# A two-layer perceiver step on one core: the stages around the main pass of the second cross attention are reordered, and the last experts come out one by one

## The chip, the cores and the metric

One program runs on one core of a Trainium2 chip. A core has a matrix engine (TensorE, PE in the profile, with PEld for its weight loads), three engines for elementwise work (VectorE = DVE, ScalarE = ACT, GpSimd = POOL) and a queue engine (SyncE = SP) that issues most transfers. Each runs its own list of instructions in order and waits on semaphores for the others. SBUF is the on-chip memory, PSUM (`bank[0]` to `bank[7]`, 512 f32 columns each) is what TensorE writes. The metric is the device time of one execution in microseconds, the median of several runs.

## The reference

64 rows of 128 pass through six operations, each with a layer norm ahead and a residual around it. `ctx` has 6272 rows (49 tiles of 128).

```python
x = x + xattn0(ctx, LN(x))   # one head of 128: softmax(q k^T / sqrt(128)) v, projections in and out
x = x + attn0(LN(x))         # 8 heads over the 64 rows, gamma and beta, v of 8 x 128 columns
x = x + ffn0(LN(x))          # 16 heads, rotary, causal; LN; 2 of 8 experts (one matrix each), softmaxed gates; LN
x = x + xattn1(ctx, LN(x))   # 16 heads of 64 over ctx: softmax(q k^T / sqrt(128)) v, projection
x = x + attn1(LN(x))         # linear attention, elu + 1, 16 heads of 8, sigmoid gate per head
x = x + moe1(LN(x))          # 2 of 8 experts, 128 -> 256 -> 128 with gelu; LN of xt + o per expert, weighted sum
```

## The kernel before, in words

Everything is one function, `build`, which writes out by hand the list of each engine; there is no scheduler. `sig(name)` is a semaphore, `after(step)` a wait for a named step of VectorE or TensorE, `own(ins)` makes VectorE wait for its own instruction. f16 matmuls are used in pairs of high and low halves (`_hi`, `_lo`), so that the result keeps f32 accuracy.

- Start. SP loads `ctx` in six chunks of 8 tiles and one of 1. TensorE transposes a chunk, ScalarE writes its high half (`ctxT_hi`), VectorE the low half (`ctxT_lo`, `split_lo`) and the maximum of a first, rough score (`scores1_hi`, `cm1`). GpSimd makes `ctx_lo`.
- First attention. From all maxima comes one shift per query (`max1`, `max1_row`, `shift1`). `scores1(b)` starts a bank with the shift and adds 24 small matmuls, ScalarE takes two exponentials of the bank (`P_hi` in f16, `p1` in f32), VectorE the low half `P_lo` and a running sum `acc`, and `weighted1` sums over the context. `den1` is the denominator, `y1` the projected result, `x1` the new rows. `wvg` and `bvg` are sums of weights that the second operation needs.
- Middle. The second and third operations are chains of small steps, one engine after another. Between them TensorE folds weights for the main pass (`fold4`, copied by ScalarE in `fold_copy`) and runs `busy(n, b)`: n matmuls of 512 columns whose results are not read.
- Main pass (the fourth operation). 1024 query columns in 8 groups, 50 positions: `scores4`, VectorE adds the shift (`shifted`), ScalarE takes two exponentials (`exponentials`), GpSimd makes the low half, `weighted_hi` and `weighted_lo` sum. Strips (`strip_scores`, `strip_max`) find the next group's maxima meanwhile, in two banks in turn, so a strip waits for the maximum of the one before the last. `queries4(j)` are ScalarE's copies of the queries.
- Tail. The fifth operation is a chain like those in the middle. In the sixth, the hidden layer (`h6`, `hz6`), then four pairs of experts: the bias and the residual (`dup`) are put into PSUM, 32 f32 passes add the second matrix, then statistics, the scaling `o6b`, the weights `wf6` and four last sums into `out6`; `x6` is stored.

## Time and profile before

| | |
|---|---|
| median of 3 runs | 264.89 us (264.27 to 266.43) |
| profiled execution | 266.57 us, its span 264.8 us |
| busy in the span | PE 254.0, DVE 190.2, ACT 164.5, POOL 129.6 us |
| main pass | about 78 to 238 us of the span |
| granted TensorE clock, mean | 1.0 |

Rows are from the profiled execution. In a timeline a row is one or several instructions of the same form; a bracket at its end says how long the engine was idle before it and which instruction released it. "x4" with f32 operands means passes: an f32 matmul shows two.

### The profile page before, as it was taken

How to read it: one execution, taken by the hardware profiler on the slowest of the kernel's cores; microseconds unless marked ns; L12 is line 12 of the kernel's file. 1: busy time of each engine (PE TensorE's matmuls, PEld its weight loads, DVE VectorE, ACT ScalarE, POOL GpSimd, SP SyncE). 2: the span in 40 equal slices, each digit the busy share in tenths (PEclk: the TensorE clock that was granted, in tenths of full speed). 3: DMA queues.
4: the chain of work that ended last, by engine and by line, in shares of the span. 5: the costliest groups of instructions: out<-in, count | busy, mean ns of one | idle time of the engine just before them, and what ended most of it. 6: DMA issues, size and time to landing. Idle time of an engine off the chain costs nothing.

```text
span 264.8 us, 7752 instructions
## 1 busy us (share of the span) xinstructions
PE 254.0 (96%) x3329; PEld 208.4 (79%) x3329; DVE 190.2 (72%) x429; ACT 164.5 (62%) x317; POOL 129.6 (49%) x82
## 2 busy tenths in 40 slices
PE   7998999999997999999999999999999999999995
PEld 7755955555665999999999998999999999984393
DVE  4497964445389898788968889968888964555434
ACT  2787744356487576665756876756665757784430
POOL 0386000101004676666687997966665766740020
PEclk9999999999999999999999999999999999999999
DMA  6990497000000000000000000000000000000000
GB/s 189 407 268 8 136 414 225 0 2 0 0 0 2 2 1 2 2 2 2 2 0 4 4 2 2 0 4 2 2 2 0 2 4 2 2 2 0 1 2 5
DMA packets 4236, 11.34 MB, mean 43 GB/s; under 512 B 917, under 2 KB 1573, under 8 KB 3946
## 3 DMA queue, kind: packets, MB, share of 16 engines
q1 hardware_dynamic: 3912, 10.58, 11.8%
q8 instruction: 26, 0.43, 0.7%
q10 hardware_dynamic: 290, 0.27, 0.4%
q14 instruction: 8, 0.07, 0.1%
HBM read 10.82 MB, written 0.03 MB: 41 GB/s over the span
## 4 chain that ended last, share of the span: by engine, by line
PE 82%; DVE 10%; ACT 4%; DMA 2%; issue 1%; SPq 0%; ACTq 0%
PE bank L1126 12%; PE bank L1457 8%; PE bank L1500 8%; PE bank L1459 8%; PE bank L1458 8%; PE bank L1485 8%; PE bank L1487 7%; PE bank L1418 7%; DVE ctxT_lo L460 2%; DMA ctx<-in_ctx 2%; PE bank L1521 2%; DVE bank L678 1%; ACT ctx L1071 1%; DVE cm L481 1%; DVE cm L644 1%
## 5 line engine op out<-in xcount | busy, mean ns | idle before, releaser
L889 POOL TENSOR_TENSOR prob<-prob 128x1024 f16<-128x1024 f32 (+1 forms) x50 | 102.1, 2043 | 41.8 <-ACT prob L1047 41.7
L1045 ACT ACTIVATE prob<-bank 128x512 f16<-128x512 f32 (+1 forms) x100 | 59.2, 592 | 48.7 <-DVE bank L678 47.3
L678 DVE TENSOR_TENSOR bank<-bank,shift 128x512 f32<-128x512 f32 x96 | 66.3, 699 | 25.4 <-PE bank L1459 24.2
L1457 PE MATMUL bank<-qk_hi,ctxT_hi 128*128 128x128 f16 x388 | 69.9, 220 | 0.1
L1459 PE MATMUL bank<-qk_hi,ctxT_lo 128*128 128x128 f16 x388 | 69.9, 220 | 0.0
L1458 PE MATMUL bank<-qk_lo,ctxT_hi 128*128 128x128 f16 x388 | 69.8, 219 | 0.0
L644 DVE TENSOR_REDUCE cm<-bank 128x1 f32<-128x512 f32 (+1 forms) x96 | 58.6, 648 | 2.1 <-PE bank L1418 2.0
L1047 ACT ACTIVATE prob<-bank 128x512 f32<-128x512 f32 (+1 forms) x100 | 59.6, 596 | 0.0
L1485 PE MATMUL bank<-ctx_hi,prob 128*128 128x129 f16 x392 | 49.8, 220 | 0.3 <-ACT prob L1045 0.3
L1487 PE MATMUL bank<-ctx_lo,prob 128*128 128x128 f16 x392 | 49.7, 219 | 0.0
L1487 PEld LDWEIGHTS bank<-ctx_lo,prob 128*128 128x128 f16 x392 | 38.4, 98 | 4.5
L1458 PEld LDWEIGHTS bank<-qk_lo,ctxT_hi 128*128 128x128 f16 x388 | 37.9, 98 | 4.5
L1485 PEld LDWEIGHTS bank<-ctx_hi,prob 128*128 128x128 f16 x392 | 38.3, 98 | 1.0 <-issue 0.5
L1457 PEld LDWEIGHTS bank<-qk_hi,ctxT_hi 128*128 128x128 f16 x388 | 37.9, 98 | 0.7 <-issue 0.5
L1459 PEld LDWEIGHTS bank<-qk_hi,ctxT_lo 128*128 128x128 f16 x388 | 37.9, 98 | 0.0
L1418 PE MATMUL bank<-ctxT_hi,qk_hi 128*128 128x512 f16 (+1 forms) x96 | 34.6, 366 | 1.3 <-DVE cm L644 1.0
L1500 PE MATMUL bank<-ctx_hi,prob 128*128 128x129 f16 x392 | 31.2, 220 | 0.3 <-DVE prob L689 0.3
L1126 PE MATMUL bank<-ctxT_hi,ident 128*128 128x512 f16 x100 | 27.8, 382 | 0.0
L1500 PEld LDWEIGHTS bank<-ctx_hi,prob 128*128 128x128 f16 x392 | 24.9, 98 | 0.8 <-DVE prob L689 0.4
L1126 PEld LDWEIGHTS bank<-ctxT_hi,ident 128*128 128x128 f16 x100 | 8.0, 97 | 9.6 <-issue 3.2
L922 ACT ACTIVATE roots<-mv,eps 64x1 f32<-64x1 f32 x8 | 2.4, 295 | 15.8 <-DVE mv L418 15.8
L865 POOL TENSOR_TENSOR xfb<-xf,wide 64x128 f32<-64x128 f32 x1 | 0.5, 481 | 23.7 <-DVE xf L563 23.7
(386 smaller groups left out, 372.3 us busy)
## 6 DMA issues: line engine op xcount, KB each, us to landing
w<-in_ctx SPq DMA_DIRECT2D x4, 512.0 KB, 8.4
w<-in_w SPq DMA_DIRECT2D x2, 1024.0 KB
ctx<-in_ctx SPq DMA_DIRECT2D x2, 512.0 KB, 6.0
wv<-in_L_attn_Wv SPq DMA_DIRECT2D x1, 512.0 KB, 11.9
w<-in_w SPq DMA_DIRECT2D x2, 256.0 KB, 8.0
ew<-in_ew SPq DMA_DIRECT2D x1, 512.0 KB
w<-in_wq4n SPq DMA_DIRECT2D x1, 512.0 KB, 4.1
w<-in_wk4t SPq DMA_DIRECT2D x1, 512.0 KB, 5.4
```

What stands on the lines that cost most here:

```text
L644: v.reduce_max(dst, bank[6 + n % 2][:, 0:width], AX).then_inc(sig("strip_max"), 1)
L678: v.tensor_tensor(o, o, over(shift4[:, g % 4, :], 4), ALU.add).then_inc(sig("shifted4"), 1)
L889: g.tensor_tensor(pl4[:, s, 0:width], P[:, s, 0:width], ph4[:, s, 0:width], ALU.subtract).then_inc(sig("prob4_lo"), 1)
L1045: a.activation(ph4[:, s, at], bank[2 * s + j][:, 0:width], ACT.Exp, scale=SOFT).then_inc(sig("prob4_hi"), 1)
L1047: a.activation(P[:, s, at], bank[2 * s + j][:, 0:width], ACT.Exp, scale=SOFT).then_inc(sig("prob4"), 1)
L1126: return mm(o, lhsT, rhs, start=True, stop=True)
L1457: mm(o, ctxT_hi[:, tile, :], qk_hi[:, at], start=(i == 0), stop=False)
L1458: mm(o, ctxT_hi[:, tile, :], qk_lo[:, at], start=False, stop=False)
L1459: ins = mm(o, ctxT_lo[:, tile, :], qk_hi[:, at], start=False, stop=(i == len(tiles) - 1))
L1485: mm(o[:, 0:D + 1], ph4[:, s, a:a + 128], ctx_hi1[:, tile, 0:D + 1], start=(kind == "block" and b == 0 and (g % 2 == 0 or g == GROUPS - 1) ...
L1487: ins = mm(o[:, 0:D], ph4[:, s, a:a + 128], ctx_lo[:, tile, :], start=False, stop=False)
L1500: ins = mm(sums4(p, t)[:, 0:D + 1], pl4[:, s, a:a + 128], ctx_hi1[:, tile, 0:D + 1], start=False, stop=(kind == "rest" and (i == len(todo) ...
```

## The change

Six groups of edits; the order inside the main pass stays.

- Start: chunk 0 is loaded as two DMAs; the first query key `qk1` is made ahead of the first transposes; dummies on `up16` are 4, 4 and 6 in place of 14; ScalarE makes the high halves of `ctx` later than those of the transposes (`HI_AFTER`), and loads the exponential's table at the beginning; chunks 4 to 6 land in other buffers, so that the weights `w4` can be loaded after `qk1_ps`, and the later weights wait for `y1`.
- First attention: `scores1(0)` to `scores1(3)` run ahead of the shift, which `shifted1(b)` adds as a last matmul; the weighted sums come after all scores; VectorE adds to `acc` one bank later and folds it to 128 columns; `bvg` is summed behind `UT`.
- Second and third operation: `q2` ahead of `k2`; fewer dummies; the scores `s3` in two banks; the weights `wf3` in two halves; a table load behind the expert copies; fewer dummies before `xn4`'s transpose and `fold4(17)` behind it.
- First block of the main pass: TensorE adds the shift to position 0 (`shiftcols` against a scaled identity, `ident_up`), VectorE's `shifted` begins with position 1, and VectorE in place of ScalarE copies queries 128 to 639.
- Last block: the two last low halves in pieces of 512, `weighted_lo(LAST - 1)` ahead of `weighted_hi(LAST)`.
- Tail: fewer dummies before `xt6`; the residual as f16 halves; each expert pair's 4 matmuls in one go in a bank of its own; statistics, scaling and weights for each as it comes.

```diff
...
+        SCORES1 = (1, 6, 3, 5, 0, 2, 4)
+        HI_AFTER = ((0,), (), (1,), (2,), (), (3,), (4, 5, 6))
...
+                for j in range(0, n, 4 if c == 0 else n):
+                    m = min(4 if c == 0 else n, n - j)
+                    sp.dma_start(chunk[c][:, j:j + m, :], view[:, CHUNK * c + j:CHUNK * c + j + m, :]).then_inc(
+                        sig(f"ctx_loaded{c}" + ("b" if j else "")), 16)
...
-            sp.wait_ge(sig("scores1"), 4)
+            sp.wait_ge(*after("qk1_ps"))
...
+            sp.wait_ge(*after("y1"))
...
-                if b == 0:
...
+                if b == 2:
...
+                elif b > 2:
+                    own(v.tensor_tensor(acc[:, 0, 0:512], acc[:, 0, 0:512], p1[:, b - 1, :], ALU.add))
+            own(v.tensor_tensor(acc[:, 0, 0:256], acc[:, 0, 0:256], acc[:, 0, 256:512], ALU.add))
+            v.tensor_tensor(acc[:, 0, 0:128], acc[:, 0, 0:128], acc[:, 0, 128:256], ALU.add).then_inc(step("acc1"), 1)
+            dve.wait_ge(*after("u1"))
+            v.tensor_copy(UT[:], bank[7][:, 0:64]).then_inc(step("UT"), 1)
+            dve.wait_ge(sig("rows_loaded"), 16)
+            v.reduce_sum(bvg[:], row("L0_attn_bv").rearrange("p (e j) -> p e j", j=8), AX).then_inc(sig("wvg"), 1)
             dve.wait_ge(*after("den1"))
             own(v.reciprocal(rden1[:], bank[1][0:64, 0:1]))
-            dve.wait_ge(*after("u1"))
-            v.tensor_copy(UT[:], bank[7][:, 0:64]).then_inc(step("UT"), 1)
...
+                dve.wait_ge(*after(f"{name}_ps"))
+                sview = bank[S3_BANKS[half]][:, 0:256].rearrange("p (h t) -> p h t", t=64)
+                own(v.reduce_max(mx3[:, at], sview, AX))
+                v.tensor_tensor(s3v[:, at], sview, each(mx3[:, at], 64), ALU.subtract).then_inc(step(name), 1)
...
+                v.tensor_tensor(wf3[:, at], over(k("fold"), 2), each(w4_3[:, at], 64), ALU.mult).then_inc(sig("wf3"), 1)
...
+            dve.wait_ge(sig("qk4_ps"), 2)
+            later = bank[QUERY_BANKS[1]][:, 0:QUERIES[1][1] - QUERIES[1][0]]
+            v.tensor_scalar(qk_hi[:, slice(*QUERIES[1])], later, QK_UP, None, ALU.mult).then_inc(sig("qk4_hi"), 1)
             shift_rows(0)
+            v.tensor_scalar(qk32[:, slice(*QUERIES[1])], later, QK_UP, None, ALU.mult).then_inc(sig("qk4_32"), 1)
 
             for n, (kind, g, b) in enumerate(POSITIONS):
                 if kind == "block" and b == 0:
                     dve.wait_ge(sig("strip_max"), strip_number(g, STRIPS) + 1)
-                shifted(n)
-                strips_done(n)
+                if n == 1:
+                    shifted(n)
+                    strips_done(0)
+                elif n > 1:
+                    shifted(n)
+                if n:
+                    strips_done(n)
...
+            own(v.tensor_copy(xt6_hl[:, 0, :], xt6[:]))
+            v.tensor_tensor(xt6_hl[:, 1, :], xt6[:], xt6_hl[:, 0, :], ALU.subtract).then_inc(step("xt6_hl"), 1)
...
+                dve.wait_ge(sig("o6_ps"), e + 1)
                 own(v.bn_stats(st6[:, e, :], zv[e]))
-                ins = v.bn_aggr(mv6[:, e, :], st6[:, e, :])
-            ins.then_inc(step("mv6e"), 1)
-            dve.wait_ge(*after("mv6e"))
-            for e in range(4):
-                ins = v.scalar_tensor_tensor(o6b[:, e, :], zv[e], mv6[:, e, 0:1],
-                                             lng6[:, 128 * e:128 * e + 128], ALU.subtract, ALU.mult)
-            ins.then_inc(step("o6b"), 1)
-            dve.wait_ge(sig("root6e"), 1)
-            own(v.reciprocal(ve6[:, 1, :], ve6[:, 0, :]))
-            own(v.tensor_tensor(w4_6[:, 2, :], ve6[:, 1, :], w4_6[:, 1, :], ALU.mult))
-            v.tensor_tensor(wf6, over(k("fold"), 4), each(w4_6[:, 2, :], 64), ALU.mult).then_inc(step("wf6"), 1)
+                v.bn_aggr(mv6[:, e, :], st6[:, e, :]).then_inc(sig("var6"), 1)
+                dve.wait_ge(sig("var6"), e + 1)
+                v.scalar_tensor_tensor(o6b[:, e, :], zv[e], mv6[:, e, 0:1], lng6[:, 128 * e:128 * e + 128],
+                                       ALU.subtract, ALU.mult).then_inc(sig("o6b"), 1)
+                if e:
+                    dve.wait_ge(sig("root6e"), e)
+                    v.reciprocal(ve6[:, 1, e - 1:e], ve6[:, 0, e - 1:e]).then_inc(sig("rstd6"), 1)
+            dve.wait_ge(sig("root6e"), 4)
+            dve.wait_ge(sig("fw6"), 4)
+            own(v.reciprocal(ve6[:, 1, 3:4], ve6[:, 0, 3:4]))
+            v.tensor_scalar(wf6[:, 3, :], wf6[:, 3, :], ve6[:, 1, 3:4], None, ALU.mult).then_inc(sig("wf6_last"), 1)
...
+                    if n:
+                        act.wait_ge(sig("shifted4"), units_before(n) + j + 1 - units_in(0))
+                    else:
+                        act.wait_ge(sig("scores4"), j + 1)
...
-            queries4(1)
...
+            for e in range(4):
+                a.activation(wf6[:, e, :], k("fold"), ACT.Copy, scale=w4_6[:, 1, e:e + 1]).then_inc(sig("fw6"), 1)
+            for e in range(4):
+                act.wait_ge(sig("var6"), e + 1)
+                a.activation(ve6[:, 0, e:e + 1], mv6[:, e, 1:2], ACT.Sqrt, bias=eps[:, 2:3]).then_inc(sig("root6e"), 1)
+                if e:
+                    act.wait_ge(sig("fw6"), e)
+                    act.wait_ge(sig("rstd6"), e)
+                    a.activation(wf6[:, e - 1, :], wf6[:, e - 1, :], ACT.Copy, scale=ve6[:, 1, e - 1:e]).then_inc(
+                        sig("wf6"), 1)
...
-            for _ in range(14):
+            for _ in range(4):
                 one(bank[3][:, 0:128], up16[:], up16[:])
-            transposes(0)
             pe.wait_ge(*after("xnT1"))
             pe.wait_ge(*after("a0"))
             one(bank[7][:, 0:64], a0[:], xnT[:]).then_inc(step("qk1_ps"), 1)
+            for _ in range(FILL):
+                one(bank[3][:, 0:128], up16[:], up16[:])
+            transposes(0)
...
+            def shifted1(b):
+
+                n = CHUNK if b < CHUNKS else 1
+                whole = bank[SCORES1[b]][:, 0:64 * n].rearrange("p (t q) -> p t q", q=64)
+                mm(whole, up16[:], over(shift1[:], n), start=False, stop=True).then_inc(sig("scores1"), 1)
...
+                if c == CHUNKS:
+                    pe.wait_ge(sig("chunkT_lo"), 2 * (CHUNKS - 1))
+                    scores1(0)
                 scores1_hi(c)
-                busy(1, 6)
-            busy(3, 6)
+                if c < CHUNKS - 1:
+                    busy(1, 6)
...
+            scores1(1)
+            pe.wait_ge(sig("chunkT_lo"), 2 * CHUNKS)
+            scores1(2)
             pe.wait_ge(*after("max1"))
             one(bank[7][0:1, 0:128], m1[:], ident).then_inc(step("max1_row"), 1)
-            busy(3, 6)
+            scores1(3)
             pe.wait_ge(*after("shift1"))
...
+            for b in range(4):
+                shifted1(b)
...
+            for b in range(4, CHUNKS + 1):
+                scores1(b)
+                shifted1(b)
+            for b in range(CHUNKS + 1):
+                ins = weighted1(b)
...
+            one(bank[1][:, 0:64], w2[:, 0, :], xd2[:, 0, :]).then_inc(step("q2_ps"), 1)
             one(bank[2][:, 0:64], w2[:, 1, :], xd2[:, 0, :]).then_inc(step("k2_ps"), 1)
-            one(bank[1][:, 0:64], w2[:, 0, :], xd2[:, 0, :]).then_inc(step("q2_ps"), 1)
...
-            busy(6, 5)
+            busy(4, 5)
...
-            busy(4, 5)
+            busy(2, 5)
...
-            mm(bank[5][:, :], Q3[:].rearrange("p i t -> p (i t)"), Kb3[:].rearrange("p h t -> p (h t)"), start=False,
-               stop=True).then_inc(step("s3_ps"), 1)
+            for half, b in enumerate(S3_BANKS):
+                mm(bank[b][:, 0:256], Q3[:].rearrange("p i t -> p (i t)"),
+                   Kb3[:, 4 * half:4 * half + 4, :].rearrange("p h t -> p (h t)"), start=False,
+                   stop=True).then_inc(step(("s3a_ps", "s3b_ps")[half]), 1)
...
-            busy(5, 3)
+            busy(2, 3)
...
-            busy(4, 4)
+            busy(1, 4)
...
+            busy(2, 3)
             fold4(10, 11, 12, 13)
-            busy(3, 3)
-            fold4(14, 15, 16, 17)
-            busy(7, 3)
+            busy(1, 3)
+            fold4(14, 15, 16)
             pe.wait_ge(*after("xn4"))
             nc.tensor.transpose(bank[2][:, 0:64], xn[:], ident[0:64, 0:64]).then_inc(step("xnT4_ps"), 1)
-            busy(2, 3)
+            fold4(17)
...
+                    pe.wait_ge(sig("ident_up"), 1)
+                    pe.wait_ge(sig("shiftcols"), 1)
+                    for j in range(units_in(0)):
+                        mm(bank[j][:, :].rearrange("p (t q) -> p t q", q=GROUP), shiftcols[:], over(ident_up[:], 4),
+                           start=False, stop=True).then_inc(sig("scores4"), 1)
...
-            busy(9, 5)
+            output_bias(1)
+            busy(6, 4)
...
-            for b in (3, 0):
-                mm(bank[b][:, 0:256].rearrange("p (e f) -> p e f", e=2), k("dup", 64), over(xt6[:], 2), start=False,
-                   stop=False)
-            for half in range(2):
-                pe.wait_ge(sig("hz6"), half + 1)
-                for c in range(8):
-                    e, f = c // 2, c % 2
-                    ins = mm(outs[e], hz6[:, 8 * half + c, :], w26[:, 4 * half + e, f, :], start=False,
-                             stop=(half == 1 and c % 4 == 3))
-                    if half == 1 and c % 4 == 3:
-                        ins.then_inc(sig("o6_ps"), 1)
+            output_bias(3)
+            for e in range(4):
+                for i in range(2):
+                    mm(bank[OUT_BANKS[e]][:, 128:256], dup16, xt6_hl[:, i, :], start=False,
+                       stop=False)
+            pe.wait_ge(sig("hz6"), 1)
+            for e in range(4):
+                for half in range(2):
+                    if e == 0 and half:
+                        pe.wait_ge(sig("hz6"), 2)
+                    for f in range(2):
+                        ins = mm(bank[OUT_BANKS[e]][:, 128:256], hz6[:, 8 * half + 2 * e + f, :],
+                                 w26[:, 4 * half + e, f, :], start=False, stop=(half == 1 and f == 1))
+                ins.then_inc(sig("o6_ps"), 1)
...
-            busy(5, 5)
-            pe.wait_ge(*after("wf6"))
+            busy(2, 6)
             for e in range(4):
+                pe.wait_ge(sig("o6b"), e + 1)
+                if e < 3:
+                    pe.wait_ge(sig("wf6"), e + 1)
+                else:
+                    busy(3, 6)
+                    pe.wait_ge(sig("wf6_last"), 1)
...
```

VectorE at the end of the first attention (`prob` is `P_lo`, `big` is `p1`, `x` is `x1`), before:

```order
L497 TENSOR_TENSOR prob<-big,prob 128x512
L506 TENSOR_TENSOR acc<-acc,big 128x512
L497 TENSOR_TENSOR prob<-big,prob 128x512
L508 TENSOR_TENSOR acc<-acc,big 128x512
L497 TENSOR_TENSOR prob<-big,prob 128x64
L511 RECIPROCAL rden<-bank 64x1
L513 COPY UT<-bank 128x64
L515 SCALAR_TENSOR_TENSOR x<-bank,rden,xb 64x128
```

and now:

```order
L507 TENSOR_TENSOR prob<-big,prob 128x512
L512 TENSOR_TENSOR acc<-acc,big 128x512
L507 TENSOR_TENSOR prob<-big,prob 128x64
L512 TENSOR_TENSOR acc<-acc,big 128x512
L513 TENSOR_TENSOR acc<-acc 128x256
L514 TENSOR_TENSOR acc<-acc 128x128
L516 COPY UT<-bank 128x64
L518 TENSOR_REDUCE bvg<-rows 1x128
L520 RECIPROCAL rden<-bank 64x1
L522 SCALAR_TENSOR_TENSOR x<-bank,rden,xb 64x128
```

The accumulations run one bank behind the low halves, two short folds follow, and `UT` and `bvg` stand ahead of the reciprocal.

TensorE from the expert sum of the third operation (`bank<-prob`) to the first queries (`bank<-xnT,big`); `bank<-w` is `fold4`, `ctxT_hi,ident` a dummy. Before:

```order
L1379 MATMUL bank<-prob 64x128 x4
L1126 MATMUL bank<-w 128x128 x4
L1126 MATMUL bank<-ctxT_hi,ident 128x512 x3
L1126 MATMUL bank<-w 128x128 x4
L1126 MATMUL bank<-ctxT_hi,ident 128x512 x7
L1388 MATMUL bank<-const,xn 128x64
L1126 MATMUL bank<-ctxT_hi,ident 128x512 x2
L1126 MATMUL bank<-xnT,big 128x64 x2
```

and now:

```order
L1432 MATMUL bank<-prob 64x128 x4
L1160 MATMUL bank<-ctxT_hi,ident 128x512 x2
L1160 MATMUL bank<-w 128x128 x4
L1160 MATMUL bank<-ctxT_hi,ident 128x512
L1160 MATMUL bank<-w 128x128 x3
L1441 MATMUL bank<-const,xn 128x64
L1160 MATMUL bank<-w 128x128
L1160 MATMUL bank<-xnT,big 128x64 x2
```

Ahead of the transpose (`const,xn`) stand 7 folds and 3 dummies instead of 8 and 10; one fold stands behind it.

TensorE at the end; `xt,const` is the residual, `w 128x128` the experts, `w,const` their biases' sum, `w 64x128` the last sums. Before:

```order
L1661 MATMUL bank<-xt,const 128x256 x2
L1667 MATMUL bank<-w 128x128 x16
L1673 MATMUL bank<-w,const 64x128 x4
L1126 MATMUL bank<-ctxT_hi,ident 128x512 x5
L1677 MATMUL bank<-w 64x128 x4
```

and now:

```order
L1724 MATMUL bank<-w 128x128 x8
L1732 MATMUL bank<-w 128x128 x16
L1737 MATMUL bank<-w,const 64x128 x4
L1160 MATMUL bank<-ctxT_hi,ident 128x512 x2
L1746 MATMUL bank<-w 64x128 x3
L1160 MATMUL bank<-ctxT_hi,ident 128x512 x3
L1746 MATMUL bank<-w 64x128
```

The residual is 8 short f16 matmuls, and the dummies stand in two places among the last sums.

## Rows read from the trace of the kernel before

**Rows 1.** Windows: us, length, busy time of each engine (instructions), granted clock, DMA.

```profile
84.00:86.00 2.00, 1.05 (x11) 0.48 (x9) 2.00 (x5) 1.81 (x4) 2.00 (x1) 1.00 0.00 0
...
100.00:110.00 10.00, 10.00 (x162) 9.22 (x160) 8.28 (x13) 6.20 (x12) 6.91 (x4) 1.00 0.02 3
```

**Rows 2.** Timeline, first chunk: start, us, engine, line, operation [idle before, releaser].

```profile
7.59 1.97 PE L1141 MATMUL bank<-const,ctx 128*128 128x128 f32 x8 [0.18 <-DMA ctx<-in_ctx]
...
9.35 0.52 PE L1126 MATMUL bank<-xnT,a 128*128 128x64 f32 x2
...
11.06 1.09 PE L1141 MATMUL bank<-const,ctx 128*128 128x128 f32 x8
```

**Rows 3.** Timeline, first attention, TensorE, ScalarE and VectorE.

```profile
23.80 0.39 PE L1205 MATMUL bank<-shift,up 128*128 128x512 f16 x1
...
24.93 0.60 ACT L957 ACTIVATE prob<-bank 128x512 f16<-128x512 f32 x1 [0.98 <-PE bank L1211]
...
25.90 0.60 ACT L957 ACTIVATE prob<-bank 128x512 f16<-128x512 f32 x1
...
26.65 1.20 DVE L501 TENSOR_REDUCE bvg<-rows 1x128 f32<-1x1024 f32 x1
...
28.38 0.67 DVE L504 TENSOR_TENSOR acc<-big 128x512 f32<-128x512 f32 x1
...
29.70 0.68 DVE L506 TENSOR_TENSOR acc<-acc,big 128x512 f32<-128x512 f32 x1
...
37.01 0.34 DVE L515 SCALAR_TENSOR_TENSOR x<-bank,rden,xb 64x128 f32<-64x128 f32 x1 [0.53 <-PE bank L1126]
```

**Rows 4.** Timeline, second and third operation, first queries.

```profile
41.42 0.67 PE L1126 MATMUL bank<-prob,Q 128*128 128x256 f32 x2 [0.23 <-ACT Q L980]
...
43.96 0.27 PE L1286 MATMUL bank<-const,ctx 128*128 128x128 f32 x1
...
45.48 1.04 PE L1126 MATMUL bank<-ctxT_hi,ident 128*128 128x512 f16 x4
...
52.38 1.10 PE L1328 MATMUL bank<-prob,Q 128*128 128x512 f32 x2
...
53.52 0.69 DVE L578 TENSOR_REDUCE mx<-bank 128x8 f32<-128x512 f32 x1 [1.25 <-PE bank L1328]
...
60.53 0.34 DVE L600 SCALAR_TENSOR_TENSOR y<-za,tiny,wide 64x128 f32<-64x128 f32 x1
...
61.67 0.27 PE L1362 MATMUL bank<-const,y 64*128 64x64 f32 x1
...
64.09 1.28 ACT L1015 ACT_TABLE_LOAD   x1
...
65.92 1.06 PE L1379 MATMUL bank<-prob 128*64 128x128 f32 x8 [0.32 <-ACT prob L1018]
...
70.65 1.08 ACT L971 ACTIVATE big<-bank 128x512 f32<-128x512 f32 x2
...
71.45 0.27 PE L1388 MATMUL bank<-const,xn 64*128 64x64 f32 x1
...
72.73 0.28 ACT L1032 ACTIVATE qk_hi<-bank 128x128 f16<-128x128 f32 x1 [0.99 <-PE bank L1126]
```

**Rows 5.** Timeline, TensorE in the first blocks of the main pass.

```profile
85.41 0.39 PE L1418 MATMUL bank<-ctxT_hi,qk_hi 128*128 128x512 f16 x1 [0.95 <-DVE cm L644]
```

**Rows 6.** Timeline, the last stage, ScalarE, TensorE and VectorE.

```profile
251.10 0.22 ACT L1109 ACTIVATE xt6T<-bank 128x64 f32<-128x64 f32 x1 [0.19 <-PE bank L1643]
...
253.34 1.13 PE L1661 MATMUL bank<-xt,const 64*128 64x256 f32 x4
...
254.39 3.84 PE L1667 MATMUL bank<-w 128*128 128x128 f32 x32
...
258.16 1.09 PE L1673 MATMUL bank<-w,const 128*64 128x128 f32 x8
...
262.27 0.28 DVE L839 TENSOR_TENSOR x<-bank,x 64x128 f32<-64x128 f32 x1 [1.18 <-PE bank L1677]
```

170 lines of the change are left out of this document (80 added, 90 removed), and 8 rows, old and new, of the table STEPS.

## The prediction

> **What bounds the kernel now.** I read the windows first, for where TensorE is full. In the main pass it is: 10.00 of 10 us busy, at a granted clock of 1.00, the 2.4 GHz level [rows 1]. The change leaves the order in there alone, so whatever it gains must come ahead of the first full stretch and behind the last. Outside, TensorE looks nearly as busy, but much of that is `busy(n, bank)`, dummy matmuls of 512 columns whose results nobody reads. So I read the timeline of TensorE beside those of VectorE and ScalarE and asked at every step which came last: the producer, or the dummies. A TensorE row without a bracket waited for nothing, so there the dummies were late; a bracket names the producer. One matmul of 512 columns alone is a row of 0.39 us (23.80), four dummies are one of 1.04 (45.48) [rows 3, 4]: (1.04 - 0.39)/3 = 0.217 for each, and 0.17 of latency that the next one hides.
>
> **The change part by part, on the clock of the old trace.**
>
> *Start.* The pass that makes the first query key (0.52 us, 9.35) leaves the stretch between the first and second chunk's transposes [rows 2]. VectorE alternates splits and maxima without a gap from there to the maximum, so a gain here reaches the end of that chain. Chunk 0 comes in two DMAs; the first half lands no later than the whole did (7.59, where the transposes begin), the second perhaps as much later as one DMA issue. The eight transposes took 1.97 us and the next eight 1.09 [rows 2]: the first ran at about half the pace of the second though the granted clock shows no change. Ends: 1.0 gained, if the split of chunk 0 gets wholly out of the way, 0.5 lost, if the second half lands late. I take 0.3, since the three matmuls that fold the first projection still stand between and the lost pass is what I can point at. The earlier weight loads queue behind the others on SP's queue; the first work that wants them is a fold behind the second layer norm. The loads of the last stages now wait for the end of the first attention, 200 us before their use. Both cost nothing. Scores of bank 0 are put ahead of the last strip on TensorE and wait for the low half of the fifth chunk; the strip behind them is wanted by VectorE only two operations later.
>
> *First attention.* Scores of banks 0 to 3 are made before the shift is known, and one 512-column matmul per bank adds it. The first shift matmul stays at 23.80; 0.39 + 0.06 later ScalarE can start, at 24.25 and not 24.93 [rows 3]. ScalarE takes 0.97 a bank (24.93 to 25.90). Its third bank is done at 24.25 + 3 x 0.97 + 0.1 = 27.3. From there VectorE is the chain: it needed 1.32 for a low half and an accumulation (28.38 to 29.70). Now: four such pairs (banks 2 to 5) 5.3, the last small low half 0.2, the last accumulation 0.7, two folding adds of 0.4 and 0.3 (bounded by the 0.68 of the full one), so 34.2. Then the copy UT 0.25, the reduction bvg 1.2 (26.65, put behind UT), the reciprocal 0.2 and x1 at 35.9. It stood at 37.01: 1.1 gained. The weighted sums on TensorE finish before this, and so do y1 and the shortened sum of the denominator (6 passes instead of 16), both hidden under bvg. Without that cover nothing larger stands there. Ends: 0.6, where ScalarE starts no earlier; 1.5, where bvg is hidden.
>
> *Middle stages* [rows 4]. Eight edits:
> - q2 ahead of k2: the s2 matmul waited 0.23 for ScalarE's Q (41.42). Q starts one matmul sooner, and the key's copy is then last. The wait and a little of the matmul: 0.3.
> - 6 to 4 dummies before the e2 transposes: 43.96 waited for nothing. 0.43, the price of two.
> - 4 to 2 before `turned`: the matmuls follow the four dummies directly; the second half of `turned` was only just done. 0.35 of at most 0.43.
> - One dummy fewer before xf: VectorE is nearly last there. 0.1.
> - s3 in two halves with semaphores of their own: VectorE waited 1.25 for the whole of it (53.52), took its maximum in 0.69 and then subtracted. The first half is ready a pair of passes earlier (1.10 for both, 52.38) and its maximum is shorter; the second half is delayed by the first's subtraction. With three dummies fewer behind: 0.5, between 0.2 and 0.8.
> - 4 to 1 before the y3 transpose: y3 was done at 60.53 + 0.34 = 60.87, the transpose began at 61.67 without a wait. Three dummies: 0.65.
> - Experts of the third operation: their copies waited for a table load of 1.28 (64.09), and the sum's matmuls waited 0.32 for the copies (65.92). With the load behind the copies, and the weights wf3 in halves, the two dummies ahead are last: 0.47, the wait and a part of the latency that it hid; at least 0.3, at most 1.28.
> - From there to the queries, TensorE reached the xn4 transpose at 71.45 without a wait. With 3 dummies there instead of 10 and one fold put behind the transpose, it gets there over 1.5 us sooner and then waits for xn4. But ScalarE sets the end: root, table load and two fold copies (70.65, 1.08) stand ahead of its query copy (72.73). The copies follow the table load, so ScalarE was there at 71.73 and waited 1.0 for TensorE. That 1.0 is all that is to be had.
>
> Sum 3.8; with every edit at its ends 2.8 to 4.6.
>
> *First block.* The shift of block 0 moves from two VectorE additions to two TensorE matmuls (0.43), and VectorE takes over two copies of queries from ScalarE, also 128 x 512 each (no such copy is in the trace; the 0.68 of the accumulation in [rows 3] is nearest; as low as 0.5, as high as 0.8). ScalarE's exponentials start 1 us sooner. The shift's matmuls wait for `shiftcols`, and block 1's scores queue behind that wait, as they did behind the turned shifts. TensorE's longest wait here was 0.95 us for VectorE's maximum of a strip, which frees a bank (85.41) [rows 5], in the stretch where TensorE is busy only 1.05 of 2 us [rows 1]. VectorE's work to that point is: two additions less, two copies more, one small reduction taken out of the chain before. I get the strip at 85.15: 0.25 gained, between 0.4 lost and 0.9 gained.
>
> *Last block and tail.* The last low halves: VectorE's second subtraction still ends last, so 0. The dummies before xt6's transposes fall from 9 to 6, but ScalarE's copy of it waited only 0.19 for TensorE (251.10) [rows 6]: 0.19, the table load ahead of it being next. The rest on VectorE gains about as much, since two new operations fill the time. The residual by four f32 passes over 256 columns (253.34) becomes eight f16 passes of 128; the experts' 32 passes start at 253.6, not 254.39. They take (258.16 - 254.39) = 3.77. Before, all statistics and four scalings followed the last of them, then the weights, then the last matmuls; now each expert's are done under the next expert's passes. TensorE's own list is then the end: 253.6 + 3.8 = 257.4; the four bias passes 1.0 (258.16); two dummies 0.43; three sums 0.75; three dummies 0.65; the last sum 0.25 + 0.2. x6 starts at 260.65 instead of 262.27. The fourth expert's chain on VectorE and ScalarE (0.3 + 0.2 + 0.3 + 0.2 + 0.2 behind 257.55, in the sizes of the operations that it replaces) is done at 259.2, under those dummies. 1.6 gained, between 1.1 and 2.2.
>
> Sum: 0.3 + 1.1 + 3.8 + 0.25 + 1.6 = 7.1 us. The profiled execution took 266.57 (span 264.8 and 1.8 around it), so it would take 259.5. The median of the three runs is 264.89, 1.7 below it; 264.89 - 7.1 = 257.8, and I give that.
>
> **A rule against the change.** With fewer dummies, VectorE paces the weighted sums of the first attention, a bank in each 1.32 us [rows 3], with no scores left to fill TensorE between them. In the trace TensorE was busy 1.05 of 2 us around 85 us and the granted clock stayed at 1.00 [rows 1], but that stretch is short. The Trainium skill, TensorE: Matmul & The Clock Gate, Part 1, says "the default state is throttled, and activity releases the throttle". By that rule a half-busy stretch could bring the 1.2 GHz level back, and the dummies would have been worth their time; no row here shows it happening.
>
> **The rivals.**
> 1. *The clock is late or dips once.* Price by [rows 2]: a chunk's eight transposes at the lower pace cost 0.9 more. Two chunks late at the start, or some 2 us of TensorE passes on the path after the first attention, take 2 to 3 us back: 260.3 (259.3 to 262). For it: the 14 dummies ahead of the first chunk now come in groups of 4, 4 and 6 with waits between them. Against: the clock never fell in the old trace.
> 2. *More than I count.* The ends that lie on the gaining side in the start (1.0), the first block (0.9) and the tail (2.2) are partly met: 255.4.
> 3. *Slower: the clock falls in the half-busy stretch and does not come back soon.* All work after x1 is then TensorE's, dummies included, at half pace. Each microsecond of that stretch costs nearly one more, since TensorE follows itself there. The point of decision is 7 us spent low; at 11 us low the time is 257.8 + 11 = 268.8. For it: the half-busy stretch, some 6 us, is longer than the 2 us in [rows 1]. Against: the seven dummies right after x1 remain.
> 4. *Every dummy removed uncovers another wait*, so that only the restructured parts gain (1.1 + 0.47 + 0.5 + 1.6): 261.2. Against: the rows that waited for nothing.
>
> **How the numbers follow.** Forecast 257.8 (256.4 to 259.2): 0.62. Rival 1: 0.16. Rival 2: 0.10. Rival 3: 0.05. Rival 4: 0.07. 8 in 10 lie between 255.4 and 260.8. Faster by more than 1% is below 262.24, and 1% is about what a measurement of this kernel can tell: 0.90 (the forecast, rival 2, and most of rivals 1 and 4). Within 1%: 0.05, the upper ends of rivals 1 and 4 and a short fall of the clock. Slower by more than 1%: 0.05.
>
> **What would show it.** In the new trace x1 stands about 1.4 us earlier and bvg directly before it on VectorE; the expert sum of the third operation waits for no table load; the query copy follows ScalarE's fold copies at once; the strip that ended the first block's wait stands about 5.4 earlier, x6 about 7. It is wrong if the granted clock leaves 1.00, if the first chunk's second half holds up the transposes by over 1 us, or if the main pass is no longer full.

## The result, and the profile after

The changed kernel takes 263.61 us (median of 20 executions, 261.11 to 268.46). The kernel before, run beside it, takes 266.02 us (20 executions, 264.12 to 270.9). The medians of all executions lie 2.4 us apart. The ratio is 0.987, 95% interval [0.984, 0.990]: 1.3% faster, 3.4 us, where 7.1 were forecast. Ratios leave out executions more than 1.5% above the fastest of their kernel; here these are largely the ones with the lowest granted clock, so the ratios understate what the clock costs.

The profiled execution took 261.4 us (span 259.6, mean granted clock 0.987). First its windows, in the columns of [rows 1]: length, busy time of TensorE, its weight loads, VectorE, ScalarE and GpSimd with their instructions, granted clock, DMA.

```profile
26.00:30.00 4.00, 3.06 (x96) 2.86 (x91) 3.90 (x7) 3.98 (x10) 0.00 (x0) 1.00 0.01 2
30.00:34.00 4.00, 2.40 (x40) 1.64 (x36) 3.90 (x9) 0.32 (x1) 0.00 (x0) 1.00 0.01 4
34.00:38.00 4.00, 3.89 (x12) 1.70 (x12) 2.10 (x11) 1.58 (x2) 0.00 (x0) 0.60 0.59 183
...
66.00:68.00 2.00, 1.15 (x7) 0.82 (x7) 0.28 (x2) 1.99 (x5) 0.00 (x0) 1.00 0.00 0
68.00:72.00 4.00, 3.88 (x14) 2.14 (x15) 2.29 (x4) 2.41 (x7) 0.43 (x1) 0.62 0.00 0
```

This is the finding. While VectorE paces the weighted sums of the first attention, TensorE is busy 2.40 of 4 us, and behind that the granted clock falls to 0.5, the 1.2 GHz level (0.60 is a mean over the stretch). It falls again behind 66 to 68 us, where TensorE is busy 1.15 of 2. In windows of 1 us it reads 0.50 from 35 to 38 and from 69 to 72. In the kernel before, the same work stands later, x1 by 2.9 us and the xn4 transpose by 5.3. TensorE was fuller in it, and the clock stayed at 1.00:

```profile
30.00:34.00 4.00, 3.50 (x115) 3.29 (x112) 3.80 (x7) 3.08 (x8) 0.00 (x0) 1.00 0.91 300
34.00:38.00 4.00, 4.00 (x55) 2.84 (x56) 1.90 (x9) 0.76 (x2) 0.00 (x0) 1.00 1.04 403
70.00:74.00 4.00, 3.63 (x20) 1.72 (x19) 0.90 (x3) 2.41 (x6) 0.43 (x1) 1.00 0.00 0
```

Then the timeline of the changed kernel, with the rows that answer to [rows 2 to 6]: start, us, engine, line, operation, idle time before and its releaser.

```profile
6.62 1.30 PE L1177 MATMUL bank<-const,ctx 128*128 128x128 f32 x8
...
21.28 0.95 DVE L499 TENSOR_SCALAR shift<-mrow 1x64 f16<-1x64 f32 x1
...
22.72 0.60 ACT L978 ACTIVATE prob<-bank 128x512 f16<-128x512 f32 x1 [2.44 <-PE bank L1241]
...
32.77 1.20 DVE L518 TENSOR_REDUCE bvg<-rows 1x128 f32<-1x1024 f32 x1
...
34.08 0.34 DVE L522 SCALAR_TENSOR_TENSOR x<-bank,rden,xb 64x128 f32<-64x128 f32 x1
...
34.50 2.90 PE L1160 MATMUL bank<-ctxT_hi,ident 128*128 128x512 f16 x7
...
61.66 1.28 ACT L1042 ACT_TABLE_LOAD   x1
...
62.05 1.09 PE L1432 MATMUL bank<-prob 128*64 128x128 f32 x8
...
66.11 0.27 PE L1441 MATMUL bank<-const,xn 64*128 64x64 f32 x1 [0.17 <-DVE xn L433]
...
66.81 1.08 ACT L992 ACTIVATE big<-bank 128x512 f32<-128x512 f32 x2
67.78 0.28 ACT L1054 ACTIVATE qk_hi<-bank 128x128 f16<-128x128 f32 x1
...
80.81 0.39 PE L1471 MATMUL bank<-ctxT_hi,qk_hi 128*128 128x512 f16 x1 [0.21 <-DVE cm L653]
...
249.76 3.84 PE L1732 MATMUL bank<-w 128*128 128x128 f32 x32
253.53 1.09 PE L1737 MATMUL bank<-w,const 128*64 128x128 f32 x8
254.55 0.60 PE L1160 MATMUL bank<-ctxT_hi,ident 128*128 128x512 f16 x2
255.08 0.87 PE L1746 MATMUL bank<-w 128*64 128x128 f32 x6
255.89 0.82 PE L1160 MATMUL bank<-ctxT_hi,ident 128*128 128x512 f16 x3
256.64 0.43 PE L1746 MATMUL bank<-w 128*64 128x128 f32 x2
...
257.11 0.28 DVE L862 TENSOR_TENSOR x<-bank,x 64x128 f32<-64x128 f32 x1 [2.14 <-PE bank L1746]
```

The edits did what they say. The expert sum waits for no table load any more (the load at 61.66 stands behind the copies), TensorE is ready for xn4 (0.17 of waiting) and the query copy follows the fold copies at once; in [rows 4] the three waited 0.32, 0 and 0.99. The long wait for a strip [rows 5] is down to 0.21. But the seven dummies behind x1 take 2.90 us here, against 1.69 in the old trace.

Since two traces start differently (below), I compare stages, each from one VectorE operation to the next. "Full clock" is the same stage in the changed kernel or in an experiment that leaves this stage alone, in an execution whose clock is 1.00 there. The maximum m stands at 22.61 us before and at 20.34 after.

| stage, from its mark on | before, us | after, us | gained | forecast | gained at full clock |
|---|---|---|---|---|---|
| start, to the maximum m | 22.61 | 20.34 | 2.27 | 0.3 | 0.1 to 0.9 |
| m to x1 | 14.40 | 13.74 | 0.66 | 1.1 | 0.66 |
| x1 to the third operation's rotation (`rope_a`) | 13.16 | 13.46 | -0.30 | 1.18 | 1.11 (mrow_psum) |
| to the copy of y3T | 11.81 | 10.97 | 0.84 | 1.15 | 0.84 |
| to the first strip's maximum | 11.35 | 9.88 | 1.47 | 1.47 | 1.47 |
| to the last copy of u4T (main pass) | 165.96 | 166.75 | -0.79 | 0.25 | 0.55 (tail_bare) |
| to x6 | 22.98 | 21.97 | 1.01 | 1.6 | 1.01 |

The sixth and third rows hold the two falls: 1.41 us (13.46 - 12.05, the stage in mrow_psum) and 1.34 (166.75 - 165.41, in tail_bare). At full clock the change is worth 5.64 us and the start.

### The profile page after: what moved, and what is told of

Its sections match the earlier page's. It is cut to its first block, busy times and chain, and to the rows that moved or that the text cites. A ratio compares the mean times of both kernels' runs of the same rounds, so it can differ in the third digit from the quotient of the medians.

```text
span 259.6 us, 7719 instructions
## 1 busy us (share of the span) xinstructions
PE 248.1 (96%) x3299; PEld 205.2 (79%) x3299; DVE 192.8 (74%) x438; ACT 166.3 (64%) x327; POOL 130.0 (50%) x82
## 4 chain that ended last, share of the span: by engine, by line
PE 78%; DVE 14%; ACT 4%; issue 1%; DMA 1%; DVEq 0%; ACTq 0%
PE bank L1160 9%; PE bank L1510 8%; PE bank L1555 8%; PE bank L1512 8%; PE bank L1511 8%; PE bank L1540 8%; PE bank L1542 8%; PE bank L1471 7%; DVE ctxT_lo L471 2%; PE bank L1576 2%; PE bank L1732 1%; DVE cm L491 1%; DVE cm L653 1%; DMA x<-in_x 1%; DVE acc L512 1%
## 5 line engine op out<-in xcount | busy, mean ns | idle before, releaser
L687 DVE TENSOR_TENSOR bank<-bank,shift 128x512 f32<-128x512 f32 x94 | 65.0, 699 | 25.6 <-PE bank L1512 24.5
L1471 PE MATMUL bank<-ctxT_hi,qk_hi 128*128 128x512 f16 (+1 forms) x96 | 35.5, 373 | 1.3 <-ACT qk_hi L1054 0.8
L1160 PE MATMUL bank<-ctxT_hi,ident 128*128 128x512 f16 x68 | 21.4, 404 | 0.0
L1471 PEld LDWEIGHTS bank<-ctxT_hi,qk_hi 128*128 128x128 f16 x96 | 9.5, 100 | 2.7 <-DVE cm L653 1.5
L886 POOL TENSOR_TENSOR xfb<-xf,wide 64x128 f32<-64x128 f32 x1 | 0.5, 478 | 22.2 <-DVE xf L570 22.2
## 6 DMA issues: line engine op xcount, KB each, us to landing
w<-in_wq4n SPq DMA_DIRECT2D x1, 512.0 KB, 10.6
```

The costliest lines, as they stand in the source:

```text
L687: v.tensor_tensor(o, o, over(shift4[:, g % 4, :], 4), ALU.add).then_inc(sig("shifted4"), 1)
L1471: mm(bank[6 + n % 2][:, 0:w], qk_hi[:, GROUP * g:GROUP * g + GROUP], ctxT[:, 512 * i:512 * i + w], start=True, stop=True).then_inc(sig("st ...
```

## The experiments

Theory A: the clock falls because the change leaves TensorE thin ahead of it, and dummies there hold it. Theory B: it falls by itself. Theory C: the dummies that remain on the path are the cost. Theory D is about a port. Of every execution here the mean granted clock over its span is known; this table gathers them by kernel. Three kernels that ran once stand in experiments 8 to 10. Each group of experiments had the kernel before run beside it again.

| kernel | executions | clock, mean (lowest to highest) | best, us | ratio to before [95%] |
|---|---|---|---|---|
| before, beside the first four | 17 | 0.993 (0.975 to 1.000) | 264.53 | 1 |
| the changed kernel | 20 | 0.981 (0.961 to 0.992) | 261.11 | 0.987 [0.984, 0.990] |
| attn_fill | 6 | 0.986 (0.980 to 0.999) | 259.74 | 0.981 [0.975, 0.988] |
| query_fill | 6 | 0.981 (0.961 to 0.993) | 260.57 | 0.986 [0.982, 0.990] |
| both_fill | 6 | 0.991 (0.987 to 1.000) | 260.32 | 0.982 [0.978, 0.985] |
| no_seven | 12 | 0.969 (0.967 to 0.980) | 262.42 | 0.994 [0.990, 0.998] |
| before, beside fewer_only and mid_back | 17 | 0.996 (0.987 to 1.000) | 264.67 | 1 |
| fewer_only | 12 | 0.991 (0.979 to 1.000) | 262.29 | 0.994 [0.989, 0.998] |
| mid_back | 6 | 0.999 (0.993 to 1.000) | 260.61 | 0.983 [0.977, 0.988] |
| before, beside mid_only | 12 | 0.995 (0.975 to 1.000) | 264.55 | 1 |
| mid_only | 6 | 0.982 (0.967 to 0.999) | 259.80 | 0.983 [0.976, 0.989] |
| before, beside best1 and best2 | 11 | 0.995 (0.987 to 1.000) | 264.35 | 1 |
| best1 | 6 | 0.993 (0.974 to 1.000) | 258.98 | 0.979 [0.973, 0.984] |
| best2 | 6 | 0.991 (0.980 to 1.000) | 257.43 | 0.970 [0.963, 0.977] |

**1. attn_fill: dummies into the waits of the first attention.**

```diff
             for b in range(CHUNKS + 1):
                 ins = weighted1(b)
+                if b < CHUNKS:
+                    busy(2, 1)
             ins.then_inc(step("u1"), 1)
+            busy(3, 5)
             pe.wait_ge(*after("acc1"))
...
             one(bank[0][0:64, 0:128], UT[:], b0[:]).then_inc(step("y1"), 1)
+            busy(3, 5)
```

Expected: 

> Two dummies behind the weighted sums of each of banks 0 to 5, three behind the last, three behind the first attention's output matmul: all in time in which TensorE waits for VectorE. Theory A (the clock falls because TensorE is half idle ahead of the fall): the low stretch that the changed kernel shows at 34 to 38 us is gone, x1 stays at about 34.1, the seven dummies behind it take 1.7 and not 2.83 us, and the time is 1.3 us under the changed kernel's (about 260.1 beside 261.4); the low stretch near 70 us stays. Theory B (the clock falls by itself, whatever TensorE does there): the low stretch stays and the time is the same or up to 0.5 us longer.

Measured: from m to x1 it takes 13.73 us, as without them, and the clock reads 1.00 from 30 to 50 us: the first fall is gone. The later one stays (72 to 76 us in this execution), and one that the changed kernel's trace didn't have stands at 58 to 66. The best execution, at a clock of 0.999, took 259.74 us; the other five lie at 0.980 to 0.987 and 263.3 to 265.9. So A holds for the place. The expected gain in time doesn't show: the later falls take it back (from the copy of y3T to the first strip's maximum 12.29 us, where the changed kernel's trace has 9.88). Nor are the fillings wholly free: the three dummies behind the output matmul push back the seven behind bvg, and from x1 to the rotation it takes 12.61 us at a clock of 1.00, where it takes 12.05 without them (mrow_psum).

**2. query_fill: two dummies behind the first queries.**

```diff
             queries(0, 0, 1)
+            busy(2, 3)
             pe.wait_ge(sig("qk4_hi"), 1)
```

Expected: 

> Two dummies behind the matmuls of the first queries, where TensorE waits 0.75 us for ScalarE. Theory A: the low stretch at 69 to 72 us is gone, the first weighted sums of the main pass stand 1.0 to 1.2 us earlier against the first strip, and the time is 1.1 us under the changed kernel's (about 260.3 beside 261.4); the low stretch at 34 to 38 stays. A milder form of A: so short a filling is too little, since the stretch before it (64-row f32 matmuls) is thin as well; then the low stretch stays and the time is the same within 0.3. Theory B: same as the milder form, here and in the kernel with both fillings.

Measured: no fall at 69 to 76 us in its trace, but one from 33.6 to 43.8, one from 60.9 to 67.7 and one from 241.8 to 245.2. Ratio as that of the change. One filled place alone buys nothing that can be measured.

**3. both_fill: both.**

Expected: 

> Both fillings. Theory A: granted clock 1.00 in all or nearly all executions, time 2.4 us under the changed kernel's best executions (about 259.0), and the spread between executions (7 us in the changed kernel) shrinks to that of the kernel before or less. Theory B: no change of the clock, 261.4 to 262, the same spread.

Measured: the mean clock rises from 0.981 to 0.991, the executions lie within 4.1 us instead of 7.4, and the best one is at 1.00. Not 1.00 in nearly all, as A had it: its windows show why.

```profile
26.00:30.00 4.00, 4.00 (x105) 3.31 (x102) 3.69 (x6) 4.00 (x10) 1.05 (x2) 1.00 0.02 7
30.00:34.00 4.00, 4.00 (x92) 3.05 (x89) 3.86 (x8) 2.31 (x6) 0.00 (x0) 1.00 0.01 2
34.00:38.00 4.00, 4.00 (x26) 1.86 (x25) 3.75 (x14) 0.98 (x2) 0.00 (x0) 1.00 0.29 63
56.00:60.00 4.00, 3.88 (x17) 1.94 (x16) 1.99 (x8) 2.52 (x6) 0.84 (x1) 0.79 0.00 0
60.00:64.00 4.00, 4.00 (x13) 3.00 (x13) 1.83 (x12) 0.93 (x5) 0.00 (x0) 0.50 0.00 0
```

26 to 38 us is full and at 1.00. The clock falls at 58.3, though TensorE is shown busy 9.53 of the 10 us from 50 to 60: several of the dummies that stood between the small passes there are among those that the change took out.

**4. no_seven: the seven dummies behind bvg left out.**

```diff
-            busy(7, 5)
             pe.wait_ge(*after("xn2"))
```

Expected: 

> The seven dummies behind the bvg reduction are left out, nothing else. Theory A (dummies there bring the clock back): the second layer norm's transposes begin 1.2 to 1.4 us earlier, but the low stretch lasts longer, into the second attention, and the time is 0 to 3 us over the changed kernel's. Theory C (the dummies on the path are the cost themselves, the clock would come back without them): 1.2 to 1.4 us under the changed kernel's time.

The timeline of TensorE in this kernel:

```profile
35.75 0.36 PE L1318 MATMUL bank<-const,xn 64*128 64x64 f32 x1 [1.54 <-DVE xn L433]
35.91 0.74 PE L1160 MATMUL bank<-w 64*128 64x128 f32 x2
...
38.26 1.06 PE L1160 MATMUL bank<-ctxT_hi,ident 128*128 128x512 f16 x2
```

The transposes start 2.02 us behind x1's start (33.73 to 35.75), where the changed kernel took 3.25 (34.08 to 37.33): the path is 1.2 us shorter. But the low stretch lasts from 34.9 to 41.8 and not from 34.8 to 38.2, and two more follow (58.8 to 65.6, 72.5 to 75.9). The length of one trace's low stretch shows little by itself: with the seven dummies in place it was 6.8 us in mid_only and bvg_back and 10.2 in query_fill. What counts is that the clock is 0.968 or less in 10 of 12 executions, in the changed kernel in 3 of 20, and that the ratio goes from 0.987 to 0.994 (the intervals touch). C is out: left out, the dummies bring no gain. A had it right.

**5. fewer_only: the kernel before, 18 dummies less.**

```diff
             fold4(1, 2)
-            busy(6, 5)
+            busy(4, 5)
             fold4(3)
-            busy(4, 5)
+            busy(2, 5)
...
-            busy(1, 3)
             pe.wait_ge(*after("xf"))
...
-            busy(5, 3)
+            busy(2, 3)
...
-            busy(4, 4)
+            busy(1, 4)
...
             fold4(14, 15, 16, 17)
-            busy(7, 3)
```

Expected: 

> The kernel before with one part of the change alone: 18 dummies less in the middle stages (6 to 4, 4 to 2, 1 to 0, 5 to 2, 4 to 1, and the 7 ahead of the xn4 transpose left out). By the prediction's own terms at full clock: 0.43 + 0.35 + 0.1 + 0.2 + 0.65 + 1.0 = 2.7 us faster, 264.2 beside 266.9 on this chip. Theory A (dummies hold the clock): the mean granted clock falls below the kernel before's 0.993, with low stretches behind 59 and behind 70 us, and of the 2.7 us 0 to 1 is left. Theory B (the clock falls by itself as often as in the kernel before): 2.7 us, same clock.

Measured: its profiled execution had the clock at 1.00 throughout, and there the prediction's prices hold: from x1 to the first strip's maximum 33.77 us (35.29 to 69.06), before 36.32 (37.01 to 73.33), 2.55 gained of 2.7. Over all executions the ratio is 0.994, and the mean time 265.95 us where the kernel before beside it has 266.83. The mean clock is 0.991 and 0.996 beside it, with executions of either kernel from 0.987 to 1.000, so a fall of the clock is not clear here. Of the twelve, three at 1.00 took 262.3 to 263.0, the rest 265.3 to 270.1, all but one of them at 0.979 to 0.992. So the dummies removed alone gain their 2.5 us where the clock holds, and on the mean of all 0.9. A's word that the clock falls as a rule was too strong here: the first attention of this kernel is not thinned.

**6. mid_back: both fillings and ten of the dummies back.**

```diff
-            busy(4, 5)
+            busy(6, 5)
...
-            busy(2, 5)
+            busy(4, 5)
...
-            busy(2, 3)
+            busy(5, 3)
...
-            busy(1, 4)
+            busy(4, 4)
```

Expected: 

> The changed kernel with both fillings and with ten of the middle stages' dummies put back (4 to 6, 2 to 4, 2 to 5, 1 to 4). Theory A: no low stretch at 58 to 65 us any more, granted clock 1.00 in most executions, the path 1.5 to 1.9 us longer than with both fillings at full clock (260.3), so 261.5 to 262.5 with executions within 2.5 us of each other. Theory B: the clock as with both fillings (mean 0.991), 264 us.

Its windows:

```profile
30.00:34.00 4.00, 4.00 (x59) 2.45 (x56) 3.86 (x9) 0.23 (x1) 0.00 (x0) 1.00 0.00 0
...
50.00:60.00 10.00, 9.79 (x63) 5.68 (x62) 4.60 (x15) 6.10 (x11) 0.84 (x1) 1.00 0.01 2
60.00:66.00 6.00, 6.00 (x35) 3.98 (x35) 4.00 (x20) 2.97 (x8) 0.45 (x1) 1.00 0.00 0
66.00:68.00 2.00, 1.72 (x14) 1.28 (x13) 0.72 (x3) 1.97 (x4) 0.00 (x0) 1.00 0.00 0
68.00:72.00 4.00, 3.63 (x22) 1.82 (x19) 2.69 (x5) 3.42 (x10) 0.43 (x1) 1.00 0.00 0
```

The clock is 1.00 in five of six executions and 0.993 in the sixth, in the kernel before beside it in 6 of 17. All six lie between 260.61 and 263.27 us, median 261.98 where the changed kernel has 263.61: the same program, 30 dummies longer, loses nothing by them and keeps its clock. That is A's point, and B, which expected 0.991 and 264 us, is out.

**7. mid_only: the ten dummies without the fillings** (the diff of 6 on the changed kernel).

Expected: 

> The changed kernel with the ten middle dummies put back and neither filling. Theory A (each fall follows the thin stretch right ahead of it): the low stretches at 34 to 38 and at 69 to 72 us stay, none at 58 to 65, mean granted clock 0.985 to 0.989 against 0.999 with the fillings and 0.981 without any of it, mean time 263 to 264.5. Rival E (it is the sum of TensorE's work over the stages that counts, wherever it stands): the clock near that of the kernel before (0.993 to 0.996) and 262.

```profile
30.00:34.00 4.00, 2.44 (x53) 1.93 (x49) 3.86 (x9) 0.76 (x1) 0.00 (x0) 0.94 0.02 4
34.00:38.00 4.00, 4.00 (x11) 1.67 (x11) 2.29 (x11) 1.58 (x2) 0.00 (x0) 0.50 0.39 99
...
62.00:66.00 4.00, 4.00 (x13) 3.15 (x13) 1.97 (x12) 0.64 (x4) 0.00 (x0) 0.50 0.00 0
```

Mean clock 0.982 and mean time 264.8 us, a little worse than A expected: E is out. A's word that no fall stands at 58 to 65 was wrong for this execution: with the middle's dummies as in mid_back the clock still fell at 60.8, behind an earlier fall at 33.5 and ahead of one at 74.5. Two of the six executions kept it (0.999; 259.80 and 262.20 us). Whether the first fall brings on the second (at half pace the stages' waits shift) or chance does, this one trace doesn't tell; it stays open. The thin stretch ahead of 34 us has to be filled in any case.

Two other traces limit A further. In mrow_psum (experiment 10), which has no filling, TensorE is as thin ahead of x1, busy 2.44 of 4 us from 29 to 33, and the clock stays at 1.00 until 55.3:

```profile
31.00:32.00 1.00, 0.01 (x1) 0.00 (x0) 0.93 (x4) 0.00 (x0) 0.00 (x0) 1.00 0.00 0
```

In tail_bare (experiment 9) TensorE is busy 1.15 of 2 us from 66 to 68, as in the changed kernel, and no fall follows. So a thin stretch makes a fall likely and doesn't decide it; what decides in one execution no run here shows.

**8. bvg_back: the reduction behind the first low half again.**

```diff
+                if b == 0:
+                    dve.wait_ge(sig("rows_loaded"), 16)
+                    v.reduce_sum(bvg[:], ...).then_inc(sig("wvg"), 1)
...
             v.tensor_copy(UT[:], bank[7][:, 0:64]).then_inc(step("UT"), 1)
-            dve.wait_ge(sig("rows_loaded"), 16)
-            v.reduce_sum(bvg[:], ...).then_inc(sig("wvg"), 1)
```

Expected: 

> The reduction bvg stands behind the first low half again. From the maximum to x1 the changed kernel takes 13.74 us (20.34 to 34.08). If bvg stands on VectorE's chain behind UT and mostly in a wait for ScalarE behind the first low half: 13.0, and the seven dummies, which queue behind the matmul that waits for bvg, no longer end behind xn, so that from x1 to xd takes 2.3 us and not 2.9 (what it takes at full clock with both fillings). Rival: bvg delays the second low half by its whole 1.2 us and x1 stays where it is.

VectorE's timeline:

```profile
26.49 1.20 DVE L511 TENSOR_REDUCE bvg<-rows 1x128 f32<-1x1024 f32 x1
...
35.73 0.16 DVE L522 RECIPROCAL rden<-bank 64x1 f32<-64x1 f32 x1 [0.47 <-PE bank L1291]
36.50 0.34 DVE L524 SCALAR_TENSOR_TENSOR x<-bank,rden,xb 64x128 f32<-64x128 f32 x1 [0.61 <-PE bank L1162]
```

From m to x1 14.32 us: 0.6 more, and neither of the two expected times. UT itself stands 0.58 later behind m (12.87 us, in the changed kernel 12.29), since bvg now delays the second low half. Behind UT VectorE waits 0.47 and 0.61 for the denominator and the output matmul, which the 1.20 of bvg covered. The cover that the prediction named was real and nearly as long as what it covered.

**9. tail_bare: no dummies behind the experts' bias** (`busy(2, 6)` and `busy(3, 6)` left out).

Expected: 

> The five dummies behind the experts' bias in the last stage are left out. From the first statistics of an expert to x6 the changed kernel takes 6.15 us (250.96 to 257.11). If TensorE's own list is the end, as the prediction has it, 4.9 to 5.1. Rival (the fourth expert's chain on VectorE and ScalarE is just behind): 5.6 to 5.8.

```profile
252.25 1.09 PE L1737 MATMUL bank<-w,const 128*64 128x128 f32 x8
253.18 1.36 PE L1744 MATMUL bank<-w 128*64 128x128 f32 x8
...
254.58 0.28 DVE L862 TENSOR_TENSOR x<-bank,x 64x128 f32<-64x128 f32 x1 [0.89 <-PE bank L1744]
```

4.90 us from the first statistics to x6 and not 6.15. TensorE's own list was the end, as forecast, and five of its entries were dummies with nothing behind them.

**10. mrow_psum: the row maximum in PSUM.**

```diff
-            own(v.reduce_max(mrow1[:], bank[7][0:1, 0:128]...
+            mrow1 = bank[7][0:1, 128:192]
+            own(v.reduce_max(mrow1, bank[7][0:1, 0:128]...
```

Expected: 

> The changed kernel with the row maximum of the first attention kept in PSUM instead of SBUF; nothing else. In the changed kernel's trace the small VectorE operation that makes the shift takes 0.95 us (0.18 in the kernel before), ends as one of GpSimd's ctx_lo operations ends, and the row of scores is in SBUF. Theory D (it waits for a port that GpSimd holds): 0.2 us, ScalarE's first exponential 1.65 us behind the maximum m and not 2.38, and x1 0.3 to 0.7 us sooner behind m than 13.74 (less than 0.7, if the low halves, which read two SBUF operands, then meet GpSimd instead). Rival (the operation is slow for another reason): 0.95, all as it was.

```profile
20.94 0.21 DVE L500 TENSOR_SCALAR shift<-bank 1x64 f16<-1x64 f32 x1
...
21.64 0.60 ACT L979 ACTIVATE prob<-bank 128x512 f16<-128x512 f32 x1 [1.72 <-PE bank L1242]
...
22.76 3.06 DVE L508 TENSOR_TENSOR prob<-big,prob 128x512 f16<-128x512 f32 x3 [0.48 <-ACT big L980]
```

0.21 us instead of 0.95, and ScalarE starts 1.66 behind m instead of 2.38. x1 stands 13.44 behind m, 0.30 sooner: the first two low halves, which take 0.69 each where GpSimd is done, take 1.62 and 0.91 here while it still subtracts (0.91 and 0.76 in the changed kernel; the row of 3.06 us holds three). D holds as far as the wait for GpSimd goes, with its limit.

**11 and 12. best1 and best2.** best1 is mid_back with experiments 9 and 10 and with `busy(4, 5)` in place of `busy(7, 5)` behind bvg; best2 differs in what is put back: only 2 to 4 behind the third operation's scores and 1 to 3 ahead of y3's transpose.

Expected: 

> Both fillings, the ten dummies of the middle stages back, seven dummies behind bvg cut to four, the row maximum in PSUM, and no dummies behind the experts' bias. Theory A: granted clock 1.00 in most executions; against the kernel with the ten dummies back (mean 261.9) 1.25 less in the tail, 0.6 less behind x1 and about 0.3 at the shift: mean 259.7, best 258.3, ratio to the kernel before 0.973. Rival (the four removed behind bvg let the clock fall near 40): mean granted clock under 0.995 and 261 or more.

> As the one before, but of the ten dummies only four are put back (2 to 4 behind the third operation's scores, 1 to 3 ahead of the y3 transpose). If they hold the clock: 0.8 to 1.0 us less, mean 258.8. Theory A with a thin middle: low stretches at 58 to 65 us in some executions, mean granted clock 0.990 to 0.996, mean 260 to 261.

Measured: best1 has the clock at 0.999 or more in four of six executions, 0.987 and 0.974 in two: mean time 261.3 and not 259.7, the rival's numbers, though where the clock fell in those two no trace shows. The profiled execution, 261.72 us at a clock of 0.999, lost its time elsewhere: TensorE kept its lower pace at the start until 10.4 us (see the last section), and at 23.5 us it stood idle for 1.31 us with no releaser on record, so that from m to x1 it took 14.49 us.

best2, 1.1 us shorter from x1 to the first strip (33.33 us against 34.45), has a mean clock of 0.991 and a mean time of 260.2 us, as expected of a thin middle (the kernel before beside it 266.0), and yet the best ratio of all, 0.970 [0.963, 0.977]; at 1.00 it took 257.43 and 258.87. Six executions don't settle which of the two is better. best2 beats both kernels: 3.0% under the kernel before, where the change has 1.3%.

## Why the prediction was wrong

The direction was right, the size not: 1.3% where 2.7% were forecast, outside the range. By its own steps:

- **The step that failed is the clock**, in "Against: the clock never fell in the old trace" and in "but that stretch is short". The sum prices every dummy at full clock and holds the clock at 1.00. The prediction had the mechanism (rival 1, the rule against the change, rival 3) and gave rival 1 a chance of 0.16 and rival 3 one of 0.05; its rule against the change even named the place. In the runs no execution of the changed kernel kept the clock; its best mean is 0.992: the sign of being wrong that the prediction named first came. In the profiled one the two low stretches, 34.8 to 38.2 and 68.9 to 72.3, cost 2.75 us. Experiments 4 and 6 show the cause: seven dummies less make it worse, 30 more hold the clock. And the old trace was one execution; of 17 others of the kernel before only 6 held the clock at 0.999 or more. The Trainium skill's sentence (TensorE: Matmul & The Clock Gate, Part 1) was the right one to weigh; the changed kernel's trace agrees, with 0.50 behind a stretch in which TensorE was busy 2.40 of 4 us. The trace of mrow_psum shows no such fall behind 2.44 of 4, so the sentence gives the direction and not the single execution.
- **Rival 1** came nearest, at more places than its price took in (two falls in the changed kernel's trace and not one); the measured time lies above its range.
- **First attention, 1.1:** 0.66. ScalarE's start gained nothing against m (2.32 before, 2.38 after): the 0.68 of scores put ahead went to the shift on VectorE, 0.95 us where it took 0.18 (experiment 10). From there to x1 the chain gained more than the forecast's 0.42: 0.72 (12.08 to 11.36), with bvg where it said.
- **Middle, 3.8:** 3.42 at full clock (1.11 + 0.84 + 1.47), with the expert sum and queries at the forecast 1.47. The prices of the dummies were good (experiment 5).
- **First block, 0.25:** 0.55 at full clock, inside its ends.
- **Tail, 1.6:** 1.01. The experts' passes start 0.48 sooner (14.62 behind u4T and not 15.10), not 0.79, and the list behind them takes 7.35 us, not 7.05: dummies that start behind another shape cost 0.53 and 0.75 with their latency, not 0.43 and 0.65.
- **Start, 0.3:** the 2.27 of the two traces is mostly chance, and the chance is the clock's too: in the old trace TensorE ran at half pace until 10.3 us, the first transposes included [rows 2], in the new one until 4.1 (see the last section). Where both start slowly m comes 0.2 to 0.4 sooner (22.37 in both_fill, 22.18 in bvg_back, against 22.61), where both start quickly 0.1 to 0.9 (20.80 in mid_only, 20.34 in the changed kernel and 19.98 in mrow_psum, against 20.89 in fewer_only, whose start is that of the kernel before).
- **The base:** the median of three, 264.89, lies 1.1 us under that of the twenty.

At full clock the sum would be 5.64 and 0.1 to 0.9, about 6.2 of 7.1; of the 3.7 us between forecast and measured gain, 0.9 are terms of the wrong size (7.1 - 6.2). The larger part, 2.8 (6.2 - 3.4), is a remainder; it is put down to the clock because the two falls of the profiled execution cost as much, 2.75.

## What to carry to other kernels

A dummy matmul that looks late in one trace may be holding the clock in others: before taking it out, list the granted clock of many executions, and price the stretch behind it at half pace. Put dummies into TensorE's waits for other engines first, where they cost little (in experiment 1 0.56 us, all behind x1), and take those on the path out only behind that; at the very end, where nothing follows, take them all out. Compare stages, not spans: two traces of one program can differ by 2 us at the start.
